# The last two rounds of a decoder layer's attention pipeline written apart, tile by tile

### What does this kernel compute?

```python
# second layer, cross-attention (32 heads of 8)
q = _rmsnorm(heads(x @ Wq.T)); k = _rmsnorm(k)
attn = softmax(q @ k.T * 8 ** -0.5)
x = _layernorm(x + attn @ v)
# second layer, choice of experts
logits = gelu(x @ rw1) @ rw2            # 8 experts
wgt, idx = top_k(softmax(logits), 2)    # each token goes to two of them
```

### What does the change do?

Rounds end at 7; what rounds 8 and 9 did is written out behind the loop. In it:

- The ranking of the early route is cut into `sums`, `slots`, `positions` and `pages`, put at four places of round 7 on VectorE; all sends come behind round 7 on GpSimd, with the last scaling of the queries and two norm roots between them.
- The transposes of the last pair's input stand ahead of the second half of the values of round 7.
- The last pair's queries are transposed twice, into two banks; ScalarE makes three of the four masked copies straight from PSUM, VectorE the fourth.
- The last pair's scores are handed over in four parts (tile, two banks), and its outputs, layer norm, and router go tile by tile.
- The logits of tiles 8 to 13 come between the two tiles of the last pair; the table of the gelu is loaded ahead of the last outputs. Fewer and smaller matmuls on ones are left.

```diff
-    def positions(self, dve, numbers, pos, placed):
+    def sums(self, dve):
...
+    def slots(self, dve, numbers):
+
+        do, v, e, T = self.steps, self.v, E1, self.T
...
+    def positions(self, dve, pos, placed):
+
+        do, v = self.steps, self.v
...
+    def pages(self, dve, thresholds):
 
         do, v, e, T = self.steps, self.v, E1, self.T
...
+    uses += [("xb_q", LAST), ("xb_otr", LAST - 1), ("early_keys", 0), ("xb_out", LAST - 1), ("early_table", 0)]
+    uses += [("xb_qtr", LAST), ("xb_ktr", LAST), ("r1_xtr", LAST - 1)]
+    uses += [("xb_otr", LAST, 0), ("xb_out", LAST, 0), ("xb_otr", LAST, 1), ("xb_out", LAST, 1), ("r1_h", LAST - 1)]
+    uses += [("r1_xtr", LAST, 0), ("r1_logit", 1), ("r1_h", LAST, 0), ("r1_xtr", LAST, 1), ("r1_h", LAST, 1)]
...
-                    if i == COUNTED:
-                        pool.wait_ge(fx.early_placed, 1)
-                        send(range(0, 3))
-                    if i == ORDERED:
-                        send(range(3, EARLY_TILES))
+
+                def tile_root(t):
+                    pool.wait_ge(ln_stats[2].sem, ln_stats[2].at(LAST) + t)
+                    own(pool, nc.gpsimd.tensor_scalar(rs[:, 2, t:t + 1], mv[:, 2, t:t + 1, 1], EPS_LN, None, ALU.add))
+                    nc.gpsimd.tensor_tensor(rs[:, 2, t:t + 1], rs[:, 2, t:t + 1], fx.neghalf[:, 0:1],
+                                            ALU.pow).then_inc(ln_root[2].sem, 1)
+
+                pool.wait_ge(fx.early_placed, 1)
+                send(range(0, 4))
+                pool.wait_ge(inverse.sem, inverse.at(PAIRS))
+                scaled(QN[:], 0, q_normed)
+                send(range(4, 5))
+                norm_root(2, LAST - 1)
+                send(range(5, EARLY_TILES))
+                for t in range(2):
+                    tile_root(t)
...
+                turned_pair(("xb_xtr", LAST), xtx(LAST))
+                use = ("xb_q", LAST)
+                pj.wait_full(act, use)
+                got = pj.bank(use)[:].rearrange("p (t d) -> p t d", t=2)
+                nc.scalar.activation(SQ[:], got, ACT.Square).then_inc(q_squared.sem, 1)
+                nc.scalar.activation(QN[:], got, ACT.Copy).then_inc(pj.emptied["A"], 1)
...
+                act.wait_ge(k_normed.sem, k_normed.at(LAST))
+                nc.scalar.activation(R[:], SS[:], ACT.Ln, bias=fx.epsrms[:, 0:1], scale=1.0 / D32).then_inc(logs.sem, 1)
+                act.wait_ge(logs.sem, logs.at(PAIRS))
+                nc.scalar.activation(R[:], R[:], ACT.Exp, scale=-0.5).then_inc(inverse.sem, 1)
+                use = ("xb_qtr", LAST)
+                pj.wait_full(act, use)
+                for c in range(3):
+                    last = nc.scalar.activation(QM[:, :, :, c, :].rearrange("p m s q -> p (m s) q"),
+                                                pj.bank(use)[:].rearrange("p (n q) -> p n q", q=SEQ),
+                                                ACT.Copy, scale=quarter[:, c:c + 1])
+                last.then_inc(pj.emptied["A"], 1)
+                for t in range(2):
+                    for r in range(RG):
+                        act.wait_ge(x_full.sem, x_full.at(LAST) + 2 * t + r // 2)
+                        nc.scalar.activation(WX[:, t, r].rearrange("p m c q -> p (m c q)"), SB[r][:], ACT.Exp,
+                                             scale=D32 ** -0.5).then_inc(x_used.sem, 1)
+                turned_pair(("r1_xtr", LAST - 1), xtr(LAST - 1))
+                nc.scalar.preload_act_table_set("gelu_and_others")
...
+                for t in range(2):
+                    use = ("xb_otr", LAST, t)
+                    pj.wait_full(act, use)
+                    turned_out(use, t, 0).then_inc(pj.emptied["A"], 1)
+                gelus(EARLY_PAIRS, LAST - 1)
...
+                        early.sums(dve)
...
+                    if i == COUNTED:
+                        early.slots(dve, fx.tile_row[:, 0:E1])
...
+                    if i == COUNTED:
+                        early.positions(dve, fx.pos1[:, 0:EARLY_TILES], fx.early_placed)
...
+                    if i == COUNTED:
+                        early.pages(dve, fx.thresholds)
...
+                early.keys(dve, fx.slot_no, fx.ident[:])
+                dve.wait_ge(inverse.sem, inverse.at(LAST))
+                dve.wait_ge(q_squared.sem, q_squared.at(LAST))
+                head_sums(0, SQ[:]).then_inc(summed.sem, 1)
...
+                nc.vector.tensor_scalar(QM[:, :, :, 3, :].rearrange("p m s q -> p (m s) q"),
+                                        SB[3][:].rearrange("p (n q) -> p n q", q=SEQ), quarter[:, 3:4], None, ALU.mult)
...
+                def tile_moments(t):
+                    own(dve, nc.vector.bn_stats(st[:, 2, t, :], X[:, 2 * LAST + t, :]))
+                    nc.vector.bn_aggr(mv[:, 2, t, :], st[:, 2, t, :]).then_inc(ln_stats[2].sem, 1)
+
+                def tile_apply(t):
+                    dve.wait_ge(ln_root[2].sem, ln_root[2].at(LAST) + t)
+                    x = X[:, 2 * LAST + t, :]
+                    nc.vector.tensor_scalar(x, x, mv[:, 2, t, 0:1], rs[:, 2, t:t + 1], ALU.subtract,
+                                            ALU.mult).then_inc(ln_done[2].sem, 1)
+
+                for t in range(2):
+                    use = ("xb_out", LAST, t)
+                    pj.wait_full(dve, use)
+                    cross_added(use, 2 * LAST + t, 0).then_inc(pj.emptied["D"], 1)
+                    pj.wait_emptied(dve, use)
+                    tile_moments(t)
+                tile_apply(0)
+                logits(1)
...
+                def cross_part(j, t, first):
+                    for m in range(KC):
+                        for s in range(PER):
+                            tok = slice(t * P + s * SEQ, t * P + (s + 1) * SEQ)
+                            for r in range(first, first + 2):
+                                rows = slice(32 * r, 32 * r + 32)
+                                last = nc.tensor.matmul(SB[r][s * SEQ:(s + 1) * SEQ, m * DIM:(m + 1) * DIM],
+                                                        KT[rows, m, tok], QM[rows, m, 2 * t + s], start=True, stop=True)
+                    return last
...
-                            busy(nc, SB[0], fx.ones[:], 4)
...
+                            if i == LAST and t == 1:
+                                pe.wait_ge(ln_done[1].sem, ln_done[1].at(i, 1))
+                                turn_pair(("xb_xtr", i), X[:, pair_tiles(i), :])
+                            cross_values(j, t)
...
+                for bank in (SB[3], pj.bank(use)):
+                    for m in range(KC):
+                        for t in range(2):
+                            at = (2 * m + t) * P
+                            last = nc.tensor.transpose(bank[:, at:at + P], QN[:, t, m * P:(m + 1) * P], fx.ident[:])
+                last.then_inc(pj.full, 1)
+                pe.wait_ge(k_normed.sem, k_normed.at(LAST))
+                turn_pair(("xb_ktr", LAST), KV[:, LAST % 2, 0])
+                busy(nc, SB[0], fx.ones[:], 1)
+                pj.wait_emptied(pe, ("xb_qtr", LAST))
+                pj.wait_emptied(pe, ("xb_ktr", LAST))
+                for rows in (0, 2):
+                    cross_part(LAST, 0, rows).then_inc(x_full.sem, 1)
+                use = ("r1_xtr", LAST - 1)
+                pe.wait_ge(ln_done[2].sem, ln_done[2].at(LAST - 1, 1))
+                turn_pair(use, X[:, pair_tiles(LAST - 1), :])
+                for rows in (0, 2):
+                    pe.wait_ge(x_used.sem, x_used.at(LAST, rows + 1))
+                    cross_part(LAST, 1, rows).then_inc(x_full.sem, 1)
+                pe.wait_ge(vx_full.sem, vx_full.at(LAST))
+                for t in range(2):
+                    pe.wait_ge(x_used.sem, x_used.at(LAST, RG * t + RG - 1))
+                    pe.wait_ge(xo_done.sem, xo_done.at(LAST - 1, t))
+                    cross_values(LAST, t)
...
+                for t in range(2):
+                    use = ("xb_otr", LAST, t)
+                    pj.before_fill(pe, use)
+                    pe.wait_ge(xo_done.sem, xo_done.at(LAST, t))
+                    for c in range(KC):
+                        last = nc.tensor.transpose(pj.bank(use)[:, c * P:(c + 1) * P], O2[:, t, c * P:(c + 1) * P],
+                                                   fx.ident[:])
+                    last.then_inc(pj.full, 1)
+                    busy(nc, SB[0], fx.ones[:], 1, 1)
+                    use = ("xb_out", LAST, t)
+                    pj.before_fill(pe, use)
+                    pj.wait_emptied(pe, ("xb_otr", LAST, t))
+                    turn_out(use, t, 0).then_inc(pj.full, 1)
+                pj.wait_emptied(pe, ("r1_xtr", LAST - 1))
+                channels(("r1_h", LAST - 1), xtr(LAST - 1), rw1, P)
+                busy(nc, SB[0], fx.ones[:], 1, 2)
+                for t in range(2):
+                    use = ("r1_xtr", LAST, t)
+                    pj.before_fill(pe, use)
+                    pe.wait_ge(ln_done[2].sem, ln_done[2].at(LAST, t))
```

(167 more changed lines are left out.)

45 lines of the change are left out of this document (10 added, 35 removed).

### What did one profiled run look like?

How to read it: one execution, slowest core, us unless ns; L and a number is a source line. 1 busy time by engine, 2 the same in 40 slices (tenths; PEclk the granted TensorE clock), 3 DMA queues, 4 the chain that set the end, 5 groups by cost and what they waited for, 6 DMA issues and landing times. The chain is left out here.

```text
span 1158.4 us, 29034 instructions
## 1 busy us (share of the span) xinstructions
PE 1070.5 (92%) x10270; PEld 833.3 (72%) x10271; DVE 496.1 (43%) x1339; ACT 502.9 (43%) x1303; POOL 442.4 (38%) x565
## 2 busy tenths in 40 slices
PE   8888989889799999999988999997879999999997
PEld 4466666656455677777756778775568899999997
DVE  2365655655483133333345666667346400000513
ACT  2444455445333333333434666664343343333342
POOL 2023131211147886877736664324523000200534
PEclk9999999999989999999998999999989999999999
DMA  6189559031094465565463110000176555655663
GB/s 208 42 305 361 195 174 345 2 102 56 1 329 125 160 195 159 159 193 150 126 264 124 43 48 21 20 20 29 46 264 214 175 157 177 213 178 164 219 215 102
DMA packets 119339, 176.09 MB, mean 152 GB/s; under 512 B 17440, under 2 KB 96912, under 8 KB 117776
## 3 DMA queue, kind: packets, MB, share of 16 engines
q1 hardware_dynamic: 93328, 131.86, 35.2%
q0 software_dynamic: 9696, 26.75, 7.3%
q10 hardware_dynamic: 16208, 15.96, 4.1%
HBM read 105.07 MB, written 68.16 MB: 150 GB/s over the span
## 5 line engine op out<-in xcount | busy, mean ns | idle before, releaser
L2883 PE MATMUL bank<-m_XGT,m_w 128*128 128x128 f32 x1248 | 148.1, 278 | 0.0
L2883 PEld LDWEIGHTS bank<-m_XGT,m_w 128*128 128x128 f32 x1248 | 145.2, 195 | 0.2
L2897 PE MATMUL bank<-w,m_HT 128*128 x624 | 141.0, 379 | 0.0
L2897 PEld LDWEIGHTS bank<-w,m_HT 128*128 128x128 f32 x624 | 115.7, 190 | 14.1
L2727 ACT ACTIVATE m_HT<-bank,m_b 128x128 f32<-128x128 f32 x312 | 89.2, 369 | 76.6 <-PE bank L2883 76.6
L1798 PE MATMUL bank<-m_W,m_XGT 128*128 x316 | 107.6, 463 | 0.4 <-issue 0.3
L2691 POOL DMA_INDIRECT m_GA<-ys,r_pos x32 | 31.8, 994 | 138.7 <-SPq L2642 129.7
L1655 ACT ACTIVATE m_XGT<-bank 128x256 f32<-128x256 f32 x79 | 30.3, 384 | 117.1 <-DVE m_US L1742 116.7
L1734 DVE TENSOR_TENSOR m_H<-bank,m_SG 128x176 f32<-128x176 f32 x79 | 27.0, 341 | 118.6 <-ACT m_SG L1659 118.6
L1412 POOL DMA_INDIRECT GA<-ys,r_pos x64 | 64.7, 1011 | 31.2 <-issue 20.5
L1592 POOL DMA_INDIRECT xs<-X,r_pos x64 | 63.2, 988 | 27.8 <-issue 14.6
(11 more groups left out here) (441 smaller groups left out, 2274.4 us busy)
## 6 DMA issues: line engine op xcount, KB each, us to landing
m_w<-in_m_w SPq DMA_DIRECT2D x35, 1024.0 KB, 5.3
xs<-zeros SPq DMA_DIRECT2D x1, 10112.0 KB, 34.5
ys<-zeros SPq DMA_DIRECT2D x1, 10112.0 KB, 34.2
ys<-m_US ACTq DMA_DIRECT2D x79, 128.0 KB
m_GS<-xs SPq DMA_DIRECT2D x72, 128.0 KB
w<-in_m_w SPq DMA_DIRECT2D x8, 1024.0 KB, 13.9
xs<-zeros SPq DMA_DIRECT2D x1, 6400.0 KB, 23.0
ys<-zeros SPq DMA_DIRECT2D x1, 6400.0 KB, 40.7
```

Source lines behind the costliest of these rows:

```text
L2883: last = nc.tensor.matmul(BU[i][:, c * P:(c + 1) * P], w1[:, b, m, lo:lo + P], XGT[:, b % 2, m * P:(m + 1) * P], start=m == 0, stop=m == K ...
L2897: last = nc.tensor.matmul(BY[b % 2][:, 0:DIM], HT[:, b % 2, c, :], w2[:, bass.ds(e, 1), c, :], start=c == 0, stop=c == CH - 1)
```

### How fast was the old version?

| what | value |
|---|---|
| three runs | 1155.63, 1157.33, 1158.86 us |
| profiled execution: its own time | 1160.24 us |
| profiled execution: span, granted TensorE clock | 1158.4 us, 0.979 of full speed |
| PE, DVE, ACT, POOL busy | 1070.5, 496.1, 502.9, 442.4 us |
| rounds 7, 8 and 9 of the second layer | about 778 to 841 us of the span |
| wait of the experts' first transposes for their second slot | until 848.6 us |

### What was expected?

The prediction took a chain of short handovers between engines, not one engine, as the bound; 1.9 + 1.2 + 0.5 + 2 + 2.3 = 7.9 us, 7 kept, gave 1150.3 us, between 1147.0 and 1155.0.

### Faster or slower?

New time over old: 0.9966, so close to no change.

The changed kernel took 1153.7 us (median of 15 runs, 1148.94 to 1159.7), the kernel before 1157.95 us in the same session: a ratio of 0.9966, 95% interval 0.9950 to 0.9982, so 2.1 to 5.8 us less. The profiled execution took 1155.03 us with a span of 1153.2 us, against 1160.24 and 1158.4.

What follows compares the result with a forecast made beforehand.

Steps and rivals of the forecast that it cites:

- ranking split in round 7, up to the queries' scaling: Round 7 and the input's transposes: ranking moves into norm-root waits, about 1.7 us off; 1.9 us booked in all, despite sends.
- masked copies from PSUM by ScalarE and VectorE: Last pair's queries: GpSimd's 2.70 us and a copy become three 0.6 us ScalarE copies behind four more transposes, 1.2 us off.
- exponentials handed over by pairs of banks: Last pair's exponentials, 819.47 to 824.87 with a gap, could run through in 4.2 us: 0.5 us off.
- first tile's values freed from the second's exponentials: Last pair's values: the first tile's no longer wait for the second tile's exponentials, 2 us off the 3.94.
- tail tile by tile: From the last values to the last logits' copy: 11.7 us become about 9.4 by halving each operation, 2.3 us off.
- new handovers: Allowance over the last stage's whole chain: of the 7.9 us summed, 7 are kept.
- The rival that fell: Experts' stage, from the unedited repeat: beginning earlier, its first slot meets weight loads and gives 2 us back; no chance given.
- The strongest way to the other side: Behind round 7: fewer filling matmuls halve TensorE's clock for 25 us, sends delay norms; about 1162 us, slower 0.04.

### Why was the prediction right in direction and mechanism, and the measured gain smaller?

The forecast was 1150.3 us, 7 us less than before; measured were 1153.7 us, 4.2 us less, inside the range of 1147 to 1155.

**The main cause of the gain, shown.** A chain of handovers between engines at the end of the second layer's attentions became shorter, by 6.0 us. From the first operation of the early ranking to the copy of the last logits the kernel before took 61.67 us, the changed one 54.54 us in one profiled execution and 54.55 in another. That is 7.1 us, of which 1.1 us can't be put down to the change: TensorE ran at half clock from 836 to 839 us in the profiled execution of the kernel before. At equal mean clock the whole program is 6.2 us (5.4 to 6.9) shorter, so what the stage gains arrives at the end nearly one for one, as forecast.

**The terms of the sum.** In the order of the prediction:

| step | forecast | in the traces | without the half clock in the tail of before |
|---|---|---|---|
| ranking split in round 7, up to the queries' scaling | 1.9 | 1.8 | 1.8 |
| masked copies from PSUM by ScalarE and VectorE | 1.2 | 0.5 | 0.5 |
| exponentials handed over by pairs of banks | 0.5 | 0.7 | 0.7 |
| first tile's values freed from the second's exponentials | 2.0 | 1.7 | 1.7 |
| tail tile by tile | 2.3 | 2.4 | 1.3 |
| sum | 7.9 | 7.1 | 6.0 |

Of the 7.9 us the forecast kept 7, for new handovers.

*The ranking*: with its operations put back in one lump, the queries' scaling and everything up to the last values came 1.4 us later, of which up to 0.5 us was a lower clock in that run. So 0.9 to 1.4 us of the 1.8 are the split's.

*The masked copies* are mis-sized because of a wait that the forecast left out. The copies themselves gained what was forecast: from the first of the queries' transposes to the first scores it takes 3.03 us, in the kernel before 4.09, and with the copies given back to GpSimd 4.11. But 0.6 us was lost ahead of the transposes. The scaled queries were ready at 811.50, and their transposes began only at 812.50 (0.44 us in the kernel before): they write the PSUM bank that VectorE empties with its add to X at 811.69 to 812.45, and that add stands behind the early route's ordering. The forecast counted ScalarE's copies and the transposes, and not whose turn it was at the bank.

*The values* start 4.96 us earlier (819.83 for 824.79); they still stand behind the second tile's scores, and the transposes ahead of these waited 1.19 us for the norm of the pair before, as the prediction had foreseen.

*The tail* is the other mis-sized term, and that the trace shows 2.4 us where 2.3 was forecast is luck. The forecast took the old tail at 11.7 us from the row of one execution, with the half clock in it: the last pair's product took 2.07 us there, and 1.13 us at full clock when the tail was done in pairs again in the changed kernel. That tail took 10.6 us, against 9.3 by tiles. So the tiles, with the other logits between them, are worth 1.3 us; loading the gelu's table earlier shows no gain of its own. Whether the old tail often runs at half clock isn't known, since it was profiled once; the new tail did so too in two other runs, with the ranking back in one lump and with the masked copies back on GpSimd.

**What took the time less far than 7 us.** One microsecond is in the two terms above, 6.0 for 7. The rest is the clock of the single run, as far as the record shows. The prediction set its sum against medians, as if both kernels ran at one clock. Their mean granted clock differs from run to run, and 0.001 of it is worth 0.95 us: the changed kernel's first fifteen runs spread from 1148.94 us at 0.985 to 1159.7 us at 0.973. Run again without any edit it took 1149.5 us at a median clock of 0.9835, 7.4 us less than 17 runs of the kernel before on the same chip, which had 0.982; its first fifteen runs had 0.979. Much of that half clock lies in code that the change doesn't touch: between 65 and 75 us, 243 and 253 us and 328 and 342 us the granted clock was 0.83, 0.83 and 0.76 in the first profiled execution, as in the kernel before, and 1.00 in the second, and the stage's start moved from 778.55 to 774.43. The Trainium skill says in "TensorE: Matmul & The Clock Gate" (Part 1) that the gate knows two rates, 1.2 and 2.4 GHz, and that the same kernel falls differently against it from run to run; these traces agree, with 3.04 and 1.96 us for the same eight matmuls. For the first session the clocks of the kernel before are not listed one by one, so that its 4.2 us is 6 less a lower clock is an estimate from the lines and not shown run by run. Nor does the mean clock explain everything: at equal clock the changed kernel's first fifteen runs lie 5.7 us below the kernel before and its six later ones 7.1 us, and why is open.

**The rival that fell.** It seemed that the experts' stage gave 2 us back because it began earlier: it took 320.1 us behind the last logits, against 318.0 before, and its second slot landed 0.8 us later. In the second execution it took 318.1 us and the slot was as quick as before. In the first, 0.8 us of transfer and a longer stretch at half clock (0.83 granted between 1060 and 1080 us, 0.91 in the second execution and in the kernel before) came together.

**The strongest way to the other side** was that with the filling matmuls gone the clock would fall for the 25 us behind round 7. In the two executions of the changed kernel it didn't: from 790 to the last copy it was 1.00, as in the kernel before up to 836 us, though TensorE was busy for 6.0 us between 810 and 820 us in the first and had been for 7.9 before. It did fall when GpSimd made the masked copies and TensorE waited 2.19 and 3.22 us at a time: 0.57 between 817 and 825 us. But it also fell, to 0.83 between 810 and 820 us, in the run with the tail done in pairs, whose program up to there is that of the changed kernel and whose wait for the norm was the same 1.19 us. So this danger was not excluded by the change; it stayed away in the executions that were profiled, and what decides it isn't shown.

### What carries over to other kernels?

Where a stage ends in a chain of handovers, count each step from a mark that the change doesn't touch, and sum the differences: here that gave the changed stage's length to 0.01 us in two executions, while medians of 15 and 6 runs of one kernel lay 4.2 us apart. Then read the granted clock inside the stage too, in both kernels: 1.1 of the 7.1 us here were three microseconds at half clock in the one execution of the kernel before, and the forecast's own baseline had them in it. Move operations that nobody waits for (here part of a ranking, worth about 1 us) into waits that are there anyway, and check for each one whose turn it is at a shared PSUM bank and what stands behind it on its engine: with the masked copies back on GpSimd, the norm root queued behind them came 3.2 us later. For a change of less than 1%, read the granted clock of each run before the medians.

### What did the hardware show that was not expected?

One kernel's time moved by 10.8 us within fifteen runs with nothing edited (1148.94 to 1159.7), along with a mean granted clock of 0.985 to 0.973. The stretches at half clock were not tied to the work alone: after a wait of TensorE of 2.12 us, ahead of the output product of one round of the first layer, it ran at half clock in one execution, and after 1.79 us at the same place at full clock in the other. Behind one and the same wait of 1.19 us in the last pair it ran at half clock in one run and at full clock in two. What decides it between them isn't shown here.
